# Queries grouped by DMA, two more expert blocks on ScalarE, linear attention of tiles 0 and 1 moved among the expert products

## The chip, the cores and the metric

The kernel runs on all 8 cores of one Trainium2 chip. Each core takes one sequence of 512 tokens with 128 features, all cores do the same work, and nothing is exchanged between them. The time is device microseconds of the slowest core.

TensorE (PE in the profile; PEld is its weight load) multiplies, VectorE (DVE), ScalarE (ACT) and GpSimd (POOL) do the elementwise work, and SyncE (SP) only issues DMAs. TensorE writes to PSUM, which has eight banks here: three `y_ps`, `out_ps` and `a_ps` to `d_ps` (the profile calls the last four `g_ps`).

## What is computed

The reference, cut to what matters (`x` is one sequence, `xn` its layer norm):

```python
# linear attention, 16 heads of 8
q, k, v = elu(xn @ Wq + bq) + 1, elu(xn @ Wk + bk) + 1, xn @ Wv + bv
s, z = cumulative sums over tokens of k (outer) v, and of k
values = (q . s) / (q . z + 1e-6)
lin = values @ Wo + bo

# mixture of 16 experts around a causal softmax attention, head size 64
rw = softmax over the experts with a positive logit (two best if none)     # [512, 16]
q, k, v = (sum_e rw[:, e] * (xn @ w_e) for w in (q_proj, k_proj, v_proj))   # [512, 64] each
attn = softmax(causal(q k^T / 8)) @ v
ffn = sum_e (attn * rw[:, e]) @ o_proj[e]

out = x + lin + ffn
```

## The kernel before

The 512 tokens are four tiles of 128. Every engine runs one list of steps written out by hand, in order; semaphores connect them, and an engine that waits holds all that is behind it in its list. Steps are named after what they do, with the tile as first argument.

**Expert products.** `y(i, p)` on PE makes the q, k and v products of tile i with the pair p of experts (three float16 matmuls of 384 columns, for float32 precision) in bank `y_ps[(8*i + p) % 3]`. So each block waits until the block three before it has been read. `READER` says who reads it: V is `y_add(i, p)` on DVE (scale by the routing weight and add), S is `y_scale(i, p)` on ACT (scale into `y_tmp`, or into the sum for the first), followed by `y_add(i, n)` on POOL, which adds ACT's n-th. `y_sum_v`, `y_sum_s` and `y_finish(i)` (DVE) give `qkv` of the tile.

**Softmax attention** of tile i runs over: `q_transpose`, `k_transpose` (PE), `q_high`, `k_high_part` (ACT), `q_low`, `k_low_part` (DVE), `soft_scores` (PE), `row_max` (DVE), `soft_exp` (ACT), `probs_transpose` (PE, called pt(i) below), `probs_out` (ACT), `attend` (PE), `mix(i, part)` (DVE: attention output times `rw_spread`), `mixed_high` (ACT), `mixed_low` (POOL), `add_pairs(i, part)` (PE, into `out_ps`, for tile 3 in another bank). `probs_transpose(i)` and `attend(i)` use one bank, `a_ps`, and `probs_transpose(i)` waits until `mix(i-1)` has read the attention output from it.

**Linear attention.** DVE makes q and k of all tiles (`elu`); `k_to_tokens` (PE) and `k_tokens` (ACT) turn k. `place_k` (two on ACT, two on DVE) writes `k_places`. `group_q(n)` (two on ACT, two on DVE) copies 32 rows of q into `q_groups`. `linear_scores` and `chunk_states` (PE), `mask_scores` and `mask_prefix` (DVE) follow per tile, then `la_before(i)`, `la_within(i)` (PE, together called la(i) below), which need `prefix`, `carry` and `v_blocks`. The result of tiles 0 and 1 goes to `c_ps`, that of 2 and 3 to `d_ps`. `la_guard`, `la_inverse`, `la_values` (DVE) divide; `val_transpose` (PE), `keep_values` (ACT) and `project_values` (PE) end it.

**DMAs on SP, in order:** inputs and weights; `rw_rows` to DRAM; sixteen `v_blocks` DMAs (18 KB each, 32 partitions); four `rw_spread` DMAs from `rw_rows` (512 KB each, two per half of the experts).

Before the first products PE runs `warm` matmuls. The end is `output(i)` on DVE and the store.

Of the kernel before, what the change touches and what calls it, by code (L numbers as in the profile page):

```python
# [19 lines left out]
READER = "VSSVSSVS", "VSVSVSVS", "VSVSVSVS", "VSVSVSVS"  # L20


def build(nc, x_in, gate_in, lin_in, w3_in, out_in, out):
# [29 lines left out]
    with ctx:  # L53
# [411 lines left out]
        def _(act):  # L465
# [43 lines left out]

            def group_q(n):  # L510

                act.wait_ge(q_ready, 1)
                rows = slice(C * n, C * n + C)
                a_.activation(q_groups[rows, :, n, :], q_t[rows, :].rearrange("p (c t) -> p c t", t=C),
                              ACT.Copy).then_inc(groups_s, 1)
# [966 lines left out]
```

## Time and profile before

| | us |
|---|---|
| median of 3 runs (lowest, highest) | 64.31 (63.89, 64.36) |
| the profiled execution | 64.58 |
| its span, slowest core (core 2) | 62.5 |
| spans of the other cores | 60.9 to 61.9 |
| PE, DVE, ACT, POOL busy on core 2 | 55.4, 48.4, 34.2, 41.3 |
| idle of POOL before its additions, most of it waiting for ACT | 6.7 |
| idle of ACT before its block scalings, waiting for PE | 5.4 |

The page shows busy time per engine, the span in slices, the chain of work that ended last and the costliest groups of instructions. Matmul records overlap, as they are pipelined; in the chain each counts for the time that it adds. Times below are us from the start of the span of core 2. The cores differ mainly in when the weights have landed; from the first linear score on their spans agree.

### The profile page before, as it was taken

Reading aid. Unit: us, or ns where it says so; the run is one execution under the profiler, and the core shown is the slowest. Engines: PE = TensorE matmul, PEld = TensorE weight load, DVE = VectorE, ACT = ScalarE, POOL = GpSimd, SP = SyncE. Lnnn points to the kernel's source line nnn. Section 1 sums busy time; section 2 is a strip of 40 time slices with the busy share of each in tenths; the row PEclk is TensorE's granted clock in tenths of the full one; section 3 lists DMA queues with packets and bytes.
Section 4 is the critical chain, followed back from the end, with each engine's and each line's share of the span. In section 5 each row is a group of like instructions: output and inputs, shape, how many; then the busy total and the mean of one; then the engine's idle time right before and its main releaser. Section 6 shows DMA issues by size and latency. Waiting matters only on the chain.

```text
span 62.5 us, 1746 instructions; the slowest of 8 cores (60.9 to 62.5 us)
## 1 busy us (share of the span) xinstructions
PE 55.4 (89%) x666; PEld 39.8 (64%) x666; DVE 48.4 (78%) x146; ACT 34.2 (55%) x84; POOL 41.3 (66%) x46
## 2 busy tenths in 40 slices
PE   4976999999889697975999999999999999999920
PEld 4956469347334243633967768666778789999910
DVE  2919936590889998999799999999999988538720
ACT  2510056558999568999404381769748575930000
POOL 6925974899918999199899779005798686391000
DMA  0545999982001121211152999981000000000031
GB/s 0 169 84 91 303 256 250 353 343 78 5 0 33 25 34 24 35 24 29 12 109 90 304 210 229 225 172 24 0 0 10 0 0 0 10 0 0 0 126 42
DMA packets 5527, 5.78 MB, mean 92 GB/s; under 512 B 2560, under 2 KB 3712, under 8 KB 5520
## 3 DMA queue, kind: packets, MB, share of 16 engines
q1 hardware_dynamic: 5376, 5.58, 35.1%
q8 instruction: 5, 0.08, 0.5%
q10 hardware_dynamic: 144, 0.10, 0.5%
q14 instruction: 2, 0.02, 0.1%
HBM read 5.09 MB, written 0.29 MB: 86 GB/s over the span
## 4 chain that ended last, share of the span: by engine, by line
PE 52%; DMA 17%; DVE 16%; issue 5%; SPq 4%; ACT 2%; DVEq 0%
DMA stage<-w_in 17%; PE out_ps L1316 7%; PE g_ps L1170 6%; PE y_ps L1076 5%; PE y_ps L1078 4%; PE y_ps L1077 4%; PE g_ps L1302 4%; PE g_ps L1178 4%; DVE acc_v L859 4%; PE g_ps L1326 3%; DVE q_groups L815 3%; PE g_ps L1236 2%; DVE k_t L804 2%; SPq L313 2%; DVE acc_v L855 2%
## 5 line engine op out<-in xcount | busy, mean ns | idle before, releaser
L390 POOL TENSOR_TENSOR acc_s<-acc_s,y_tmp 128x384 f32<-128x384 f32 x13 | 13.6, 1044 | 6.7 <-ACT y_tmp L545 6.1
L545 ACT ACTIVATE y_tmp<-y_ps,rw 128x192 f32<-128x192 f32 x26 | 9.3, 413 | 5.4 <-PE y_ps L1078 5.3
L1076 PE MATMUL y_ps<-w_hi,xt_hi 128*128 128x384 f16 x32 | 10.7, 335 | 1.0 <-DVE acc_v L855 0.6
L1077 PE MATMUL y_ps<-w_lo,xt_hi 128*128 128x384 f16 x32 | 10.5, 329 | 0.0
L1078 PE MATMUL y_ps<-w_hi,xt_lo 128*128 128x384 f16 x32 | 10.4, 326 | 0.0
L409 POOL TENSOR_TENSOR mixed_lo<-mixed,mixed_hi 128x512 f16<-128x512 f32 x6 | 6.9, 1159 | 2.8 <-ACT mixed_hi L567 2.8
L1088 PE MATMUL y_ps<-warm_bf 128*32 128x128 bf16 x64 | 7.9, 311 | 0.9 <-POOL warm_bf L346 0.9
L859 DVE SCALAR_TENSOR_TENSOR acc_v<-y_ps,rw,acc_v 128x192 f32<-128x192 f32 x22 | 8.1, 409 | 0.5 <-PE y_ps L1078 0.5
L1088 PEld LDWEIGHTS y_ps<-warm_bf 128*32 128x32 bf16 x64 | 6.4, 143 | 2.5 <-issue 1.6
L380 POOL TENSOR_TENSOR w_lo<-stage,w_hi 128x768 f16<-128x768 f32 x4 | 6.5, 1640 | 1.3 <-ACT w_hi L482 1.2
L1076 PEld LDWEIGHTS y_ps<-w_hi,xt_hi 128*128 128x128 f16 x32 | 3.1, 97 | 4.7 <-ACT y_tmp L545 1.8
L905 DVE TENSOR_TENSOR mixed<-rw_spread,g_ps 128x512 f32<-128x512 f32 (+1 forms) x10 | 5.3, 572 | 0.5 <-PE g_ps L1302 0.5
L1170 PE MATMUL g_ps<-q_groups,k_places 128*128 128x128 f32 x32 | 4.3, 281 | 0.7 <-DVE k_places L809 0.7
L1170 PEld LDWEIGHTS g_ps<-q_groups,k_places 128*128 128x128 f32 x32 | 3.9, 191 | 1.2 <-DVE k_places L809 1.1
L1078 PEld LDWEIGHTS y_ps<-w_hi,xt_lo 128*128 128x128 f16 x32 | 3.2, 100 | 2.2 <-issue 0.2
L482 ACT ACTIVATE w_hi<-stage 128x768 f16<-128x768 f32 x4 | 3.4, 841 | 2.1 <-DMA stage<-w_in 2.1
L1316 PE MATMUL out_ps<-eo_hi,mixed_hi 128*128 128x128 f16 x24 | 4.2, 219 | 0.0
L1316 PE MATMUL out_ps<-eo_lo,mixed_hi 128*128 128x128 f16 x24 | 4.2, 219 | 0.0
L1316 PE MATMUL out_ps<-eo_hi,mixed_lo 128*128 128x128 f16 x24 | 4.2, 219 | 0.0
L1077 PEld LDWEIGHTS y_ps<-w_lo,xt_hi 128*128 128x128 f16 x32 | 3.2, 99 | 0.9
L567 ACT ACTIVATE mixed_hi<-mixed 128x512 f16<-128x512 f32 x6 | 3.5, 626 | 0.2 <-DVE mixed L905 0.2
L545 ACT ACTIVATE acc_s<-y_ps,rw 128x192 f32<-128x192 f32 x8 | 2.9, 425 | 0.9 <-PE y_ps L1078 0.9
(171 smaller groups left out, 133.9 us busy)
## 6 DMA issues: line engine op xcount, KB each, us to landing
rw_spread<-rw_rows SPq DMA_DIRECT2D x4, 512.0 KB, 10.9
stage<-w_in SPq DMA_DIRECT2D x4, 384.0 KB, 9.4
out_pack<-out_pack_in SPq DMA_DIRECT2D x1, 776.0 KB, 11.9
v_blocks<-v_ones SPq DMA_DIRECT2D x16, 18.0 KB, 1.9
x<-x_in SPq DMA_DIRECT2D x2, 128.0 KB, 3.5
lin_pack<-lin_pack_in SPq DMA_DIRECT2D x1, 256.0 KB, 6.3
out<-out_sb SPq DMA_DIRECT2D x1, 192.0 KB, 2.1
gate_pack<-gate_pack_in ACTq DMA_DIRECT2D x1, 99.0 KB, 3.4
```

Source lines behind the costliest of these rows:

```text
L380: g.tensor_tensor(w3_lo[:, part, :], stage[:, part, :], w3_hi[:, part, :], ALU.subtract)\
L390: g.tensor_tensor(acc_s[:, i, :, :], acc_s[:, i, :, :], y_tmp[:, count % TMP, :, :], ALU.add)\
L409: g.tensor_tensor(mixed_lo[:, i, pairs, :], mixed[:, i, pairs, :], mixed_hi[:, i, pairs, :], ALU.subtract).then_inc(mixed_lo_ready, 1)
L545: a_.activation(dst, bank[:, u * W3:(u + 1) * W3], ACT.Copy, scale=rw[:, i, 2 * p + u:2 * p + u + 1]).then_inc(y_read["S"], 1)
L859: v.scalar_tensor_tensor(out=acc_v[:, i, u, :], in0=y, scalar=weight_of, in1=acc_v[:, i, u, :], op0=ALU.mult, op1=ALU.add)\
L905: v.tensor_tensor(mixed[:, i, pairs, :], rw_spread[:, pairs, i * P:(i + 1) * P], attn_ps[:, 0:P].unsqueeze(1).broadcast_to([P, n, P]), ALU ...
L1076: t_.matmul(dst, lh, rh, start=True, stop=False)
L1077: t_.matmul(dst, lh, rl, start=False, stop=False)
L1078: last = t_.matmul(dst, ll, rh, start=False, stop=True)
L1088: t_.matmul(y_ps[0][0:C, 0:P], warm_bf[:, :], warm_bf[:, 0:1].broadcast_to([P, P]), start=True, stop=True)
L1170: last = t_.matmul(tile(score_ps[i], j), k_places[:, c, :, :].rearrange("p s t -> p (s t)"), q_groups[:, c, :, :].rearrange("p g t -> p (g ...
L1316: last = t_.matmul(out_place(i), lhs[:, i, p, :], rhs[:, p, :], start=(i == 0 and p == 0 and lhs is mixed_hi and rhs is eo_hi), stop=False ...
```

## The change

- ACT reads one more block of tile 2 and one more of tile 3 (5 of 8 instead of 4), DVE fewer, with other blocks chosen.
- `group_q` is gone from ACT and DVE. Four DMAs on SP write `q_groups`, behind a quarter of the `v_blocks` DMAs; PE waits for them with `q_moved`.
- SP's order is then: half of `rw_spread`, the other twelve `v_blocks` DMAs, the other half.
- Linear attention of tiles 0 and 1 goes to `out_ps`, the bank in which `add_pairs` sums later, and stands among the expert products; `out_place` of tile 3 stays in `c_ps`.
- Every engine's list is in a new order. On ACT, `k_tokens` and both `place_k` stand ahead of `y_scale(0, 7)`, and at the end `soft_exp(3)` and `keep_values` stand behind both `mixed_high(2)`. On DVE, `mix(0)` and `mix(1)` stand between other steps than before. On PE, `add_pairs(0)` stands ahead of `attend(2)`, and `add_pairs(2)` ahead of `attend(3)`.

The diff, without declarations, the two definitions of `group_q` and the indentation of each hunk:

```diff
@@ -17,7 +17,7 @@
 NORM_EPS = 1e-12
 DEN_EPS = 1e-6
-READER = "VSSVSSVS", "VSVSVSVS", "VSVSVSVS", "VSVSVSVS"
+READER = "VSSVSSVS", "VSVSVSVS", "VSSVSSVS", "SSVSSVSV"
 def build(nc, x_in, gate_in, lin_in, w3_in, out_in, out):
...
@@ -174,7 +174,7 @@
 attn_ps = a_ps
 score_ps = (c_ps, d_ps, b_ps, a_ps)
-la_ps = (c_ps, d_ps)
+la_ps = (out_ps, d_ps)
 val_ps = b_ps
 wo_ps = d_ps
...
@@ -184,7 +184,7 @@
 def out_place(i):
-    return la_ps[0][:, 0:D] if i == NT - 1 else out_ps[:, i * D:(i + 1) * D]
+    return c_ps[:, 0:D] if i == NT - 1 else out_ps[:, i * D:(i + 1) * D]
 x_loaded = [sem(f"x_loaded{n}") for n in range(2)]
 gate_loaded = sem("gate_loaded")
...
@@ -316,21 +315,31 @@
 sp.wait_ge(rw_t_ready, 1)
 sp.dma_start(rw_rows, rw_t[:, :]).then_inc(rw_rows_stored, 16)
-sp.wait_ge(v_ready, 1)
-sp.wait_ge(v_set, 2)
-for s in range(S4):
+def move_values(s):
     for j in range(CT):
         sp.dma_start(v_blocks[C * s:C * s + C, :, j, s, :, :], v_ones[C * j:C * j + C, :, s, :, :])\
           .then_inc(v_moved, 16)
-sp.wait_ge(rw_rows_stored, 16)
-by_parity = rw_rows.rearrange("(a u) t -> u a t", u=2)
-for n in range(2):
+def spread_weights(n):
     pairs = slice(n * PAIRS // 2, (n + 1) * PAIRS // 2)
     for u in range(2):
         sp.dma_start(rw_spread[u * HD:(u + 1) * HD, pairs, :],
-                     by_parity[u:u + 1, pairs, :].broadcast_to([HD, PAIRS // 2, T]))\
-          .then_inc(rw_spread_ready[n], 16)
+                     rw_rows.rearrange("(a u) t -> u a t", u=2)[u:u + 1, pairs, :]
+                     .broadcast_to([HD, PAIRS // 2, T])).then_inc(rw_spread_ready[n], 16)
+sp.wait_ge(v_ready, 1)
+sp.wait_ge(v_set, 2)
+move_values(0)
+sp.wait_ge(q_ready, 1)
+for n in range(G):
+    rows = slice(C * n, C * n + C)
+    sp.dma_start(q_groups[rows, :, n, :], q_t[rows, :].rearrange("p (c t) -> p c t", t=C)).then_inc(q_moved, 16)
+sp.wait_ge(rw_rows_stored, 16)
+spread_weights(0)
+move_values(1)
+move_values(2)
+move_values(3)
+spread_weights(1)
 sp.wait_ge(out_ready, NT - 1)
 sp.dma_start(out[0, 0:(NT - 1) * P].rearrange("(i p) d -> p i d", p=P), out_sb[:, 0:NT - 1, :])\
...
@@ -435,29 +444,31 @@
 w3_low(3)
 y_add(0, 0)
 y_add(0, 1)
-residual()
 y_add(0, 2)
 y_add(0, 3)
+y_sum_s(0)
 add_carry(1)
 y_add(1, 0)
-y_sum_s(0)
 y_add(1, 1)
+eo_low()
 y_add(1, 2)
 y_sum_s(1)
-eo_low()
 add_carry(2)
 y_add(2, 0)
 y_add(2, 1)
 y_add(2, 2)
+y_add(2, 3)
 y_sum_s(2)
 y_add(3, 0)
 y_add(3, 1)
 y_add(3, 2)
+y_add(3, 3)
 y_sum_s(3)
 mixed_low(0, 0)
 mixed_low(0, 1)
 mixed_low(1, 0)
 mixed_low(1, 1)
+residual()
 mixed_low(2, 0)
 mixed_low(2, 1)
...
@@ -595,48 +599,48 @@
     elu_relu(1)
     y_scale(0, 4)
     y_scale(0, 5)
+    k_tokens()
+    place_k(0)
+    place_k(1)
     y_scale(0, 7)
-    k_tokens()
     y_scale(1, 1)
-    place_k(0)
     y_scale(1, 3)
-    group_q(0)
-    group_q(1)
+    eo_high()
     y_scale(1, 5)
-    place_k(1)
+    y_scale(1, 7)
     cast_masks()
-    y_scale(1, 7)
     y_scale(2, 1)
-    eo_high()
-    y_scale(2, 3)
+    y_scale(2, 2)
+    y_scale(2, 4)
+    q_high(0)
+    k_high_part(0)
     y_scale(2, 5)
-    q_high(0)
     y_scale(2, 7)
-    k_high_part(0)
+    soft_exp(0)
+    y_scale(3, 0)
     q_high(1)
+    k_high_part(1)
     y_scale(3, 1)
-    soft_exp(0)
-    k_high_part(1)
+    probs_out(0)
     y_scale(3, 3)
+    soft_exp(1)
+    y_scale(3, 4)
+    q_high(2)
     k_high_part(2)
-    probs_out(0)
-    soft_exp(1)
-    q_high(2)
-    y_scale(3, 5)
-    y_scale(3, 7)
     mixed_high(0, 0)
+    mixed_high(0, 1)
     probs_out(1)
+    y_scale(3, 6)
     soft_exp(2)
-    mixed_high(0, 1)
-    k_high_part(3)
-    q_high(3)
     mixed_high(1, 0)
     mixed_high(1, 1)
     probs_out(2)
+    q_high(3)
+    k_high_part(3)
+    mixed_high(2, 0)
+    mixed_high(2, 1)
     soft_exp(3)
     keep_values()
-    mixed_high(2, 0)
-    mixed_high(2, 1)
     probs_out(3)
 @block.vector
...
@@ -997,65 +995,61 @@
 elu(0)
 elu(1)
 y_add(0, 6)
-group_q(2)
+place_k(2)
+place_k(3)
 y_add(1, 0)
 y_sum_v(0)
 y_add(1, 2)
 y_add(1, 4)
 mask_totals()
-place_k(2)
+y_finish(0)
 y_add(1, 6)
-group_q(3)
-place_k(3)
-y_add(2, 0)
 y_sum_v(1)
 mask_scores(0)
 mask_scores(1)
-y_add(2, 2)
+y_add(2, 0)
 mask_prefix(0)
 mask_prefix(1)
-y_finish(0)
-y_add(2, 4)
+y_finish(1)
 mask_scores(2)
-y_finish(1)
+y_add(2, 3)
+mask_scores(3)
+q_low(0)
+k_low_part(0)
+mask_prefix(2)
+mask_prefix(3)
 y_add(2, 6)
-q_low(0)
 y_sum_v(2)
-mask_prefix(2)
-k_low_part(0)
-mask_scores(3)
-y_add(3, 0)
+row_max(0)
 q_low(1)
-row_max(0)
-y_finish(2)
-mask_prefix(3)
 k_low_part(1)
 y_add(3, 2)
+y_finish(2)
 row_max(1)
-y_add(3, 4)
+la_guard(0)
+mix(0, 0)
+la_inverse(0)
+mix(0, 1)
+la_values(0)
+y_add(3, 5)
+q_low(2)
 k_low_part(2)
-q_low(2)
-y_add(3, 6)
-mix(0, 0)
-mix(0, 1)
+y_add(3, 7)
 y_sum_v(3)
-la_guard(0)
 row_max(2)
-la_inverse(0)
-y_finish(3)
 mix(1, 0)
 mix(1, 1)
+y_finish(3)
 q_low(3)
 k_low_part(3)
 la_guard(1)
-la_values(0)
 la_inverse(1)
+mix(2, 0)
+la_values(1)
 row_max(3)
-la_values(1)
 invert_sums(0, 3)
-mix(2, 0)
+mix(2, 1)
 invert_sums(3, 4)
-mix(2, 1)
 add_residual()
 mix(3, 0)
 mix(3, 1)
...
@@ -1161,8 +1155,7 @@
 if i == 0:
     pe.wait_ge(places_v, 2)
     pe.wait_ge(places_s, 2)
-    pe.wait_ge(groups_v, 2)
-    pe.wait_ge(groups_s, 2)
+    pe.wait_ge(q_moved, 16 * G)
 pe.wait_ge((elu_parts, elu_parts, k_tok_ready, v_ready)[i], (2, 4, 1, 1)[i])
 for j in range(CT):
...
@@ -1209,14 +1202,13 @@
 def la_before(i):
     o = la_place(i)
-    if i % 2 == 0:
-        pe.wait_ge(qk_low_ready, 2 * (NT - 1) - 1 + i // 2)
+    pe.wait_ge(prefix_masked, i + 1)
     if i == 0:
-        pe.wait_ge(prefix_masked, NT)
-    if i == 1:
-        pe.wait_ge(carry_ready, NT - 2)
-        pe.wait_ge(prefix_masked, NT)
+        pe.wait_ge(totals_masked, 1)
+    if i > 1:
+        pe.wait_ge(carry_ready, i - 1)
+    if i == 2:
+        pe.wait_ge(qk_low_ready, 2 * (NT - 1))
     if i:
         t_.matmul(o, tile(q_t, i), carry[:, i - 1, :], start=True, stop=False,
                   skip_group_check=True)
...
@@ -1228,6 +1220,7 @@
 def la_within(i):
     o = la_place(i)
+    pe.wait_ge(score_masked, i + 1)
     if i == 0:
         pe.wait_ge(v_moved, 16 * S4 * CT)
     for n in range(G):
...
@@ -1310,7 +1303,7 @@
 pe.wait_ge(mixed_lo_ready, mixes(i) * i + part + 1)
 if i == 0 and part == 0:
     pe.wait_ge(eo_lo_ready, 1)
-    pe.wait_ge(totals_masked, 1)
+    pe.wait_ge(val_ready, 1)
 for p in pairs:
     for lhs, rhs in ((mixed_hi, eo_hi), (mixed_hi, eo_lo), (mixed_lo, eo_hi)):
         last = t_.matmul(out_place(i), lhs[:, i, p, :], rhs[:, p, :],
...
@@ -1319,9 +1312,6 @@
 else:
     pe.wait_ge(mixed_ready, 2 * i + part + 1)
-    if part == 0:
-        pe.wait_ge(val_ready, 1)
     for p in pairs:
         last = t_.matmul(out_place(i), mixed[:, i, p, :], eo[:, p, :], start=(p == 0), stop=False,
                          skip_group_check=True)
...
@@ -1363,67 +1353,67 @@
 tile_states()
 y(1, 5)
 y(1, 6)
+linear_scores(0)
+linear_scores(1)
 y(1, 7)
 y(2, 0)
-y(2, 1)
-linear_scores(0)
-linear_scores(1)
-y(2, 2)
 chunk_states(0)
 chunk_states(1)
+y(2, 1)
+linear_scores(2)
+y(2, 2)
+linear_scores(3)
 y(2, 3)
+q_transpose(0)
+k_transpose(0)
 y(2, 4)
-linear_scores(2)
-k_transpose(0)
+chunk_states(2)
 y(2, 5)
+chunk_states(3)
 y(2, 6)
-q_transpose(0)
-y(2, 7)
-chunk_states(2)
-linear_scores(3)
-q_transpose(1)
-y(3, 0)
-soft_scores(0)
-y(3, 1)
-k_transpose(1)
-chunk_states(3)
-y(3, 2)
-y(3, 3)
-y(3, 4)
-soft_scores(1)
-k_transpose(2)
-q_transpose(2)
-probs_transpose(0)
-y(3, 5)
-y(3, 6)
-attend(0)
-y(3, 7)
-soft_scores(2)
 la_before(0)
 la_within(0)
+y(2, 7)
+soft_scores(0)
 la_before(1)
 la_within(1)
+y(3, 0)
+q_transpose(1)
+k_transpose(1)
+y(3, 1)
+y(3, 2)
+probs_transpose(0)
+y(3, 3)
+soft_scores(1)
+y(3, 4)
+attend(0)
+q_transpose(2)
+k_transpose(2)
+y(3, 5)
 probs_transpose(1)
+y(3, 6)
+soft_scores(2)
+attend(1)
+y(3, 7)
 la_before(2)
 la_within(2)
-attend(1)
+probs_transpose(2)
 la_before(3)
+la_within(3)
+add_pairs(0, 0)
+add_pairs(0, 1)
+attend(2)
 q_transpose(3)
 k_transpose(3)
-la_within(3)
-add_pairs(0, 0)
-probs_transpose(2)
+add_pairs(1, 0)
 soft_scores(3)
-add_pairs(0, 1)
-attend(2)
+add_pairs(1, 1)
 val_transpose()
-add_pairs(1, 0)
-add_pairs(1, 1)
+add_pairs(2, 0)
+project_values()
+add_pairs(2, 1)
 probs_transpose(3)
-project_values()
 attend(3)
-add_pairs(2, 0)
-add_pairs(2, 1)
 add_pairs(3, 0)
 add_pairs(3, 1)
 add_pairs(3, 2)
```

## Rows read from the trace of the kernel before

**Rows 1.** Stretches, core 2: start:end, length; busy PE, PEld, DVE, ACT, POOL; clock; DMA
```profile
16.30:29.10 12.80, 10.30 (x78) 4.72 (x77) 12.07 (x26) 11.23 (x31) 9.81 (x10) 1.00 0.15 25
```

**Rows 2.** Timeline of PE: start, duration, engine, line, operation, [idle before <-releaser]
```profile
29.11 2.05 PE L1170 MATMUL g_ps<-q_groups,k_places 128*128 128x128 f32 x16 [0.67 <-DVE k_places L809]
```

**Rows 3.** Chain of waits in order of time: start, time it adds, what
```profile
40.58 0.16 PE y_ps L1078
...
43.93 0.16 PE y_ps L1078
...
44.47 0.17 PE g_ps L1225
...
46.24 0.37 PE g_ps L1295 x2
...
47.53 0.64 PE g_ps L1302 x4
...
49.16 0.40 PE g_ps L1236 x32
...
51.83 0.72 PE g_ps L1302 x6
...
52.99 1.34 PE out_ps L1316 x24
...
54.77 0.89 PE g_ps L1256 x8
55.67 0.95 PE g_ps L1302 x8
...
57.96 1.85 PE g_ps L1326 x16
```

**Rows 4.** Timeline of DVE: reads, mixes, y_finish, row maximum, values
```profile
40.25 0.56 DVE L875 TENSOR_TENSOR qkv<-sum_v,sum_s 128x384 f32<-128x384 f32 x1
...
43.71 0.74 DVE L859 SCALAR_TENSOR_TENSOR acc_v<-y_ps,rw,acc_v 128x192 f32<-128x192 f32 x2
44.37 1.27 DVE L905 TENSOR_TENSOR mixed<-rw_spread,g_ps 128x512 f32<-128x512 f32 x2
...
46.40 0.54 DVE L890 TENSOR_REDUCE neg_max<-g_ps 128x1 f32<-128x384 f32 x1
...
47.12 1.24 DVE L875 TENSOR_TENSOR qkv<-sum_v,sum_s 128x384 f32<-128x384 f32 x1
...
50.31 0.41 DVE L924 TENSOR_TENSOR val<-g_ps,den 128x256 f32<-128x256 f32 x1
```

**Rows 5.** Timeline of ACT around the turning of k
```profile
22.40 0.60 ACT L520 ACTIVATE k_tok<-g_ps 128x512 f32<-128x512 f32 x1 [1.11 <-PE g_ps L1156]
23.06 0.73 ACT L545 ACTIVATE acc_s<-y_ps,rw 128x192 f32<-128x192 f32 x2
23.68 0.72 ACT L507 ACTIVATE k_places<-k_t,gate_pack 128x512 f32<-128x512 f32 x1
```

**Rows 6.** Instructions of v_blocks: duration ns min/median/max, first and last start; landing
```profile
L323 SPq DMA_DIRECT2D v_blocks<-v_ones x16: 601/602/739, 18.5 to 28.3; - x16
...
DMA to landing us min/median/max: 1.8/1.9/2.0
```

**Rows 7.** The same of rw_spread
```profile
L331 SPq DMA_DIRECT2D rw_spread<-rw_rows x4: 616/628/1393, 29.0 to 31.0; - x4
...
DMA to landing us min/median/max: 8.4/10.9/12.7
```

**Rows 8.** Timeline of ACT near the end
```profile
51.92 0.69 ACT L573 ACTIVATE probs<-y_ps,neg_max 128x512 f32<-128x512 f32 x1 [0.72 <-DVE neg_max L890]
...
53.52 1.14 ACT L567 ACTIVATE mixed_hi<-mixed 128x512 f16<-128x512 f32 x2
54.81 0.60 ACT L578 ACTIVATE probs_t<-g_ps 128x512 f32<-128x512 f32 x1 [0.15 <-PE g_ps L1295]
```

**Rows 9.** Stretches of core 6, columns as in rows 1
```profile
8.00:12.00 4.00, 4.00 (x36) 2.85 (x36) 2.30 (x13) 3.28 (x6) 3.24 (x4) 0.50 1.02 327
```

More of the change, by code:

```diff
@@ L249, in build @@
         v_moved = sem("v_moved")
-        groups_v = sem("groups_v")
-        groups_s = sem("groups_s")
+        q_moved = sem("q_moved")
         places_v = sem("places_v")
@@ L508, in place_k @@
                               scale=place_mask[:, s:s + 1]).then_inc(places_s, 1)
[L510 to L515, printed above, removed]
             def k_tokens():
@@ L810, in place_k @@
                                 place_mask[:, s:s + 1], None, ALU.mult).then_inc(places_v, 1)
-            def group_q(n):
-                dve.wait_ge(q_ready, 1)
-                rows = slice(C * n, C * n + C)
-                v.tensor_copy(q_groups[rows, :, n, :], q_t[rows, :].rearrange("p (c t) -> p c t", t=C))\
-                 .then_inc(groups_v, 1)
             def values():
```

## The prediction

> **What bounds the kernel now.** I read the stretches first. From 16.3 to 29.1 us TensorE is busy 10.30 of 12.80 us while VectorE is busy 12.07 and ScalarE 11.23 [rows 1]: the readers of the product banks set the pace. At 29.11 the first linear-score matmul has waited 0.67 us for `k_places` [rows 2]. Then I followed the chain of waits. From 29.11 to 59.81 (57.96 + 1.85) it stays on TensorE, piece after piece without a gap [rows 2, 3]. So time can be won only in the 2.5 us idle before 29.1, and anything after that makes TensorE wait lengthens the run one for one. Last I read the timelines of VectorE and ScalarE, for durations and for who waits for whom in the new orders.
>
> **Removed.** VectorE loses its two `group_q` copies of q and two block reads of tiles 2 and 3 (43.71 to the next start at 44.37, so 0.66 each) [rows 4]; ScalarE loses two copies and gains two reads. TensorE's work is the same instruction for instruction. VectorE's relief pays only if TensorE gets ahead by it, and one of those copies lies in front of the last `k_places`.
>
> **Step 1, the linear scores start at 27.7.** y(1,2) reuses the bank of y(0,7). Before, ScalarE read y(0,7) ahead of `k_tokens` and then stood idle 1.11 us until 22.40, when k had been transposed: the bank was free by 21.3 [rows 5]. Now `k_tokens` (0.60) and two `place_k` (0.72 each) stand ahead of that read, and they start no earlier than 22.40. Records of one engine overlap by 0.1 (43.71 + 0.74 against 44.37), so the read starts at 22.40 + 0.50 + 2 x 0.61 = 24.12 and, with 0.73 for a block, frees the bank at 24.85, 3.5 us later. y(1,2) starts at 24.9, and everything TensorE has queued behind it waits with it. Then come y(1,2) to y(1,6), 5 x 0.49 (three matmuls of 0.16, [rows 3]), and `tile_states`, 0.33: 27.7. Before, y(1,7), y(2,0) and y(2,1), 1.47 us, also lay ahead of the scores: 27.7 + 1.47 = 29.2 against 29.11. The relief is spent and nothing won.
>
> **Step 2, the DMAs, hidden.** SP issues a `v_blocks` DMA every 0.65 us from 18.5 on, each landing after 1.9 [rows 6]. The four of `move_values(0)` take it to 21.1. The four new `q_groups` DMAs aren't in this trace; each moves 128-byte runs on 32 partitions. Lower bound of an issue 0.60 (`v_blocks`), upper 1.39 (the longest of `rw_spread`) [rows 6, 7]; I take 0.65, as shape and partitions are those of `v_blocks`. The last lands 1.3 after its issue ends (1.9 - 0.65): 21.1 + 2.6 + 1.3 = 25.0, at worst 21.1 + 5.6 + 1.3 = 28.0; needed at 27.7, so 0 to 0.3 us of stall. Half of `rw_spread` follows, then twelve `v_blocks` (7.8 us, issued by 33, by 36 at worst). These stand behind the first half's 1 MB, which lands 8.4 to 10.1 after issue [rows 7], so at 31.5 to 37; all values are in by 34 to 38. The second half lands by 42, at worst 46, for `mix(0,1)` at 45.3.
>
> **Step 3, TensorE up to y(3,2).** Before, 29.11 to the end of y(3,2) at 40.74 is 11.63 us [rows 3]. The new order puts the same work there, the 1.47 of step 1, and linear attention of tiles 0 and 1, 44.47 to 46.24 = 1.77. So y(3,2) ends at 27.7 + 14.87 = 42.6, `la_within(0)` is reached at 38.4 (values in by 34 to 38: covered), and the readers keep ahead of it. The closest: POOL's `eo_low` now stands ahead of tile 1's last addition, so `y_finish(1)` starts only at 34.2 and `mask_scores(3)` ends at 36.9, against `chunk_states(3)` at 37.2; and y(3,1) is read by 43.4 for y(3,4) at 43.5. The work between y(3,2) and attend(0) is 1.6: attend(0) ends at 44.2.
>
> **Step 4, first new wait: pt(1).** `probs_transpose(1)` needs both halves of `mix(0)`, since they read the bank it writes. VectorE: y(3,2) read 42.75 to 43.4, `y_finish(2)` 0.56 to 43.95, `row_max(1)` to 44.3, guard, `mix(0,0)`, inverse, `mix(0,1)` (1.27 for the two mixes, 0.36 between [rows 4]): 46.0. TensorE has only q/k transposes and y(3,5) to do, until 44.9, and y(3,6) stands behind pt(1). Before, la(0) and la(1) stood exactly here: they were the cover, and they have moved ahead. 1.1 us idle. Then `soft_scores(2)` needs `k_low_part(2)`, behind `la_values(0)` 0.33, y(3,5) 0.66 and two low parts, 0.5: 47.5. TensorE is there at 46.85: 0.65 idle. Scores 0.38, attend(1) 0.64, y(3,7) 0.49: **y(3,7) ends at 49.0** (before: 44.09).
>
> **Step 5, the serial tail.** Everything then hangs on VectorE's order, `y_add(3,7)`, `y_sum_v(3)`, `row_max(2)`, `mix(1)`, and on `mix(2)` put behind `q_low(3)`:
> - result 0.15, read 0.66, sum 0.66 (before, from 45.64, the end of the mixes, to 46.40 less a guard of 0.1), row_max(2) 0.54 - 0.1, mix(1) 1.27 [rows 4]: 52.2. TensorE has la(2) only (0.9), pt(2) waits, 2.2 us idle.
> - pt(2) 0.37, la(3) 0.9, add_pairs(0) 1.34, attend(2) 0.72, q/k transposes 0.22: 55.75 [rows 3].
> - from k transposed to `la_values` took 1.15 before (49.16 to 50.31 [rows 3, 4]), with the inverse 1.4: `mix(2,0)` starts at 57.15.
> - mix(2,0) 0.6, la_values 0.33, row_max(3) (0.54 for 384 columns, estimated 0.6 to the next start for 512), reciprocal 0.1, mix(2,1) 0.67: 59.45.
> - ScalarE, where `soft_exp(3)` and `keep_values` now stand behind `mixed_high(2,1)`: 0.57, 0.69, 0.60 [rows 8]: 61.3.
> - project_values 0.89, add_pairs(2,1) 0.67, pt(3) 0.44, probs_out(3) 0.60 and 0.1 of hand-over: 64.0.
> - attend(3) 0.95, mix(3,0) 0.45, the last 16 matmuls 1.85: **67.3**. Before, add_pairs(2) ran behind attend(3) and covered mix(3).
>
> y(3,7) to the end of TensorE is 18.3 us, of which TensorE works 12.6. The final output, store and exit took 62.5 - 59.8 = 2.7 before. Span 70.0 against 62.5: +7.5 us. The profiled execution took 64.58, 0.27 over the median; on the median 64.31 the change gives **71.8 us**.
>
> **A rule weighed.** `y_finish` took 0.56 with POOL idle and 1.24 beside POOL's `mixed_low` [rows 4]; in the new order `y_finish(2)` at 43.4 meets POOL's `y_add(3,0)` (from 43.4 on). I take 0.56, the near row being without overlap; 1.24 adds 0.7 to pt(1) and to the end, 72.5. The Trainium skill, "SBUF — State Buffer", Who interferes with whom, says VectorE and GpSimd share a port pair under an exclusive lock, so that one blocks for the other's whole instruction. By that rule `y_finish(2)` would wait out the addition, which speaks for 72.5; the two rows agree with it in direction.
>
> **Rivals.**
> - *The relief counts (faster).* VectorE was 94% busy ahead of 29.1 (12.07 of 12.80 us). If its two copies were what TensorE waited for, all 2.5 idle us could come back and the rest stay gapless: 61.8, or 63 with half of them. Against it: the held bank of y(0,7), and the tail. It decides only if y(3,7) is done by 59.8 - 18.3 = 41.5, or the tail overlaps as it did. 0.07.
> - *The tail stays gapless.* Steps 4 and 5 wrong, step 1 right: 27.7 + 1.47 is the old pace, 64.4. 0.05.
> - *Port contention*, as weighed: 72.5 to 73. 0.10.
> - *The values come late.* The twelve small DMAs wait behind 1 MB, and SP may be held back as it was on the 1.39 us issue; `la_within(0)` at 38.4 then waits 1 to 3 us and all else with it: 73 to 75. For it: the 8.4 to 12.7 us landings; against: 0 to 4 us of slack. 0.11.
> - *The clock falls.* In the tail TensorE idles up to 2.2 us at a time. Core 2 kept granted clock 1.00 (2.4 GHz) with 2.5 us idle spread over 12.8 [rows 1]; core 6 had 0.50 (1.2 GHz) from 8 to 12 us, busy 4.00 of 4.00 [rows 9]. TensorE's part of the chain in the tail is 8.4 us; half of it at 0.50 adds 4: 74 to 77. 0.08. The Trainium skill, "TensorE: Matmul & The Clock Gate", What's actually happening, says the throttled clock is the default and sustained activity releases it; by that, a tail with gaps is where it may be lost.
> - *A milder tail*, 66 to 68: 0.03. The forecast itself: 0.56.
>
> **The numbers.** Two sides may be off together: without the waits of step 4 (1.75) and with 1.7 less of a tail of 18.3 it is 68.3; with late values or port waits on top 75. Left outside: 0.07 + 0.05 + 0.03 and about 0.03 of the clock, 0.18. About 1% (0.6 us) is what a measurement here can tell from none. Faster by over 1%: 0.07; within: 0.05; slower: 0.88.
>
> **What would show it.** In the changed kernel's profile, times shifted by its own start: y(1,2) right behind ScalarE's late read of y(0,7), and the linear scores near 27.7 (step 1); no TensorE wait on DMA at the scores or at `la_within(0)` (step 2); TensorE gapless from 25 to 44.5 (step 3); waits of about 1 us ahead of pt(1) and 0.6 ahead of `soft_scores(2)` (step 4); two us ahead of pt(2), an ACT chain `mixed_high`, `soft_exp`, `keep_values` ahead of project_values, VectorE idle there, span near 70 (step 5). I am wrong if TensorE is still gapless after y(3,7), or if y(1,2) starts before ScalarE has placed k.

## The result and the profile after

The changed kernel takes **76.44 us** (median of 4 runs, 75.33 to 77.75) against 64.14 of the kernel before beside it: ratio 1.182, with a 95% interval of 1.167 to 1.197. The forecast was 71.8, range 68.3 to 75.0. "Slower" was right; the size was not, and the time lies above the range. The ratios here leave out executions in a slower state of the chip (two of these four), the medians do not. The profiled execution took 75.33; its slowest core is core 5 with 73.5 us, the others 71.3 to 73.4.

From the page (busy time, and the granted clock in 40 slices of 1.84 us):

```profile
span 73.5 us, 1751 instructions; the slowest of 8 cores (71.3 to 73.5 us)
...
PE 56.6 (77%) x666; PEld 40.3 (55%) x666; DVE 45.5 (62%) x140; ACT 34.0 (46%) x86; POOL 43.0 (58%) x48
...
PEclk9999999999996589999999999999955999999999
```

VectorE is relieved, as the change says (48.4 to 45.5 us), and no engine has become a bound: all are idle more. The new thing is in the clock row, two dips where the kernel before had none on its slowest core. The stretches of core 5 place them (columns as in [rows 1]):

```profile
22.00:24.00 2.00, 0.48 (x2) 0.28 (x3) 0.74 (x3) 2.00 (x6) 0.46 (x1) 0.70 0.43 73
24.00:26.00 2.00, 2.00 (x8) 0.88 (x6) 0.74 (x2) 0.43 (x3) 1.12 (x2) 0.50 0.40 159
26.00:28.00 2.00, 2.00 (x35) 1.25 (x34) 1.51 (x4) 1.92 (x5) 0.18 (x1) 0.95 0.81 232
...
52.00:54.00 2.00, 0.70 (x4) 0.73 (x5) 1.62 (x3) 1.82 (x4) 1.21 (x2) 0.88 0.00 0
54.00:56.00 2.00, 2.00 (x46) 1.59 (x45) 0.00 (x0) 0.49 (x1) 2.00 (x3) 0.50 0.00 0
56.00:58.00 2.00, 2.00 (x26) 2.00 (x24) 0.00 (x0) 0.00 (x0) 0.98 (x1) 0.77 0.00 0
```

A 0.50 in the clock column is the level of 1.2 GHz. Each dip begins in or right behind a wait of TensorE; from the 0.70 of the first stretch I estimate that the first one began near 22.8 us, before the wait was over at 23.52. The timelines of TensorE, SyncE, VectorE and ScalarE on core 5:

```profile
23.52 0.50 PE L1070 MATMUL y_ps<-w_hi,xt_hi 128*128 128x384 f16 x1 [1.87 <-ACT y_tmp L549]
...
27.70 1.95 PE L1163 MATMUL g_ps<-q_groups,k_places 128*128 128x128 f32 x16
...
46.58 0.41 PE L1288 MATMUL g_ps<-gate_pack,probs 128*128 128x128 f32 x2 [1.00 <-DVE mixed L903]
...
48.11 0.34 PE L1278 MATMUL g_ps<-k_high,q_halves 128*128 128x384 f16 x1 [0.64 <-DVE k_low L882]
...
53.30 0.70 PE L1288 MATMUL g_ps<-gate_pack,probs 128*128 128x128 f32 x3 [2.74 <-DVE mixed L903]
```

```profile
19.82 2.56 SPq L336 DMA_DIRECT2D q_groups<-q_t  x4
22.42 1.29 SPq L326 DMA_DIRECT2D rw_spread<-rw_rows  x2
23.75 7.58 SPq L320 DMA_DIRECT2D v_blocks<-v_ones  x12
```

```profile
43.53 1.06 DVE L873 TENSOR_TENSOR qkv<-sum_v,sum_s 128x384 f32<-128x384 f32 x1
...
50.47 1.02 DVE L864 TENSOR_TENSOR sum_v<-acc_v 128x192 f32<-128x192 f32 x1
```

```profile
21.52 1.32 ACT L518 ACTIVATE k_places<-k_t,gate_pack 128x512 f32<-128x512 f32 x2
22.74 0.72 ACT L549 ACTIVATE y_tmp<-y_ps,rw 128x192 f32<-128x192 f32 x2
```

The last row is the late read of y(0,7), the first row of TensorE the y(1,2) that waited for it. The two rows of VectorE are `y_finish(2)` and `y_sum_v(3)`. And from the chain of waits on core 5 (start, time it adds):

```profile
23.52 0.50 PE y_ps L1070
24.02 0.32 PE y_ps L1071
...
51.89 1.28 DVE mixed L903 x2
...
53.30 0.70 PE g_ps L1288 x3
...
55.60 2.09 PE out_ps L1309 x24
...
61.52 0.59 DVE mixed L903
62.13 0.63 ACT mixed_hi L571
62.76 0.67 ACT probs L577 x2
63.42 0.49 ACT val_t L534
63.96 1.16 PE g_ps L1249 x8
...
66.92 1.17 PE g_ps L1295 x8
...
68.59 2.07 PE g_ps L1316 x16
```

Two `add_pairs` parts of tile 0 take 2.09 us here and 1.34 before [rows 3]; a matmul of 384 columns adds 0.32 behind the first wait and 0.16 in the gapless stretches. In the tail the chain goes over VectorE and ScalarE, where it stayed on TensorE before.

The cores differ in when the weights land, so below every kernel is also read in two differences within a core: from VectorE's write of the routing weights (`rw`) to the first linear score (**front**), and from there to the last output (**rear**). Before: front 12.67, rear 30.73 on core 2. In the new order three expert blocks (1.47) stand behind the first score instead of ahead of it, so equal pace would be front 11.20, rear 32.20.

| | front, clock kept / fell | rear, clock kept / fell |
|---|---|---|
| after, forecast | 11.26 | 39.65 |
| after, measured | 11.34 (core 2) / 12.65 (core 5) | none kept it / 42.99 (core 5) |

### The profile page after: what moved, and what is told of

Read it like the earlier page. It is cut to its first block, busy times and chain, and to the rows that moved or that the text cites. A ratio compares the mean times of both kernels' runs of the same rounds, so it can differ in the third digit from the quotient of the medians.

```text
span 73.5 us, 1751 instructions; the slowest of 8 cores (71.3 to 73.5 us)
## 1 busy us (share of the span) xinstructions
PE 56.6 (77%) x666; PEld 40.3 (55%) x666; DVE 45.5 (62%) x140; ACT 34.0 (46%) x86; POOL 43.0 (58%) x48
## 4 chain that ended last, share of the span: by engine, by line
PE 43%; DVE 21%; DMA 12%; ACT 9%; issue 6%; SPq 4%; DVEq 0%
DMA stage<-w_in 12%; PE y_ps L1070 6%; PE g_ps L1163 5%; PE y_ps L1071 4%; PE y_ps L1072 4%; DVE mixed L903 4%; PE out_ps L1309 4%; PE g_ps L1171 3%; PE g_ps L1295 3%; DVE acc_v L857 3%; PE g_ps L1316 3%; DVE k_t L808 2%; SPq L312 2%; PE g_ps L1288 2%; PE g_ps L1249 2%
## 5 line engine op out<-in xcount | busy, mean ns | idle before, releaser
L399 POOL TENSOR_TENSOR acc_s<-acc_s,y_tmp 128x384 f32<-128x384 f32 x15 | 15.9, 1060 | 9.5 <-ACT y_tmp L549 9.0
L549 ACT ACTIVATE y_tmp<-y_ps,rw 128x192 f32<-128x192 f32 x30 | 10.8, 418 | 7.6 <-PE y_ps L1072 7.6
L857 DVE SCALAR_TENSOR_TENSOR acc_v<-y_ps,rw,acc_v 128x192 f32<-128x192 f32 x18 | 6.6, 408 | 4.8 <-PE y_ps L1072 4.8
L1082 PE MATMUL y_ps<-warm_bf 128*32 128x128 bf16 x64 | 6.7, 278 | 0.9 <-POOL warm_bf L355 0.9
L1082 PEld LDWEIGHTS y_ps<-warm_bf 128*32 128x32 bf16 x64 | 5.5, 127 | 1.7 <-POOL warm_bf L355 0.9
L1309 PE MATMUL out_ps<-eo_hi,mixed_hi 128*128 128x128 f16 x24 | 4.9, 237 | 0.9 <-POOL mixed_lo L418 0.9
L1309 PE MATMUL out_ps<-eo_lo,mixed_hi 128*128 128x128 f16 x24 | 4.9, 236 | 0.0
L1288 PE MATMUL g_ps<-gate_pack,probs 128*128 128x128 f32 x10 | 2.0, 301 | 3.7 <-DVE mixed L903 3.7
L1309 PE MATMUL out_ps<-eo_hi,mixed_lo 128*128 128x128 f16 x24 | 4.8, 235 | 0.0
L873 DVE TENSOR_TENSOR qkv<-sum_v,sum_s 128x384 f32<-128x384 f32 x4 | 3.0, 746 | 1.8 <-POOL sum_s L405 1.8
```

What stands on the lines that cost most here:

```text
L399: g.tensor_tensor(acc_s[:, i, :, :], acc_s[:, i, :, :], y_tmp[:, count % TMP, :, :], ALU.add)\
L549: a_.activation(dst, bank[:, u * W3:(u + 1) * W3], ACT.Copy, scale=rw[:, i, 2 * p + u:2 * p + u + 1]).then_inc(y_read["S"], 1)
L857: v.scalar_tensor_tensor(out=acc_v[:, i, u, :], in0=y, scalar=weight_of, in1=acc_v[:, i, u, :], op0=ALU.mult, op1=ALU.add)\
L1082: t_.matmul(y_ps[0][0:C, 0:P], warm_bf[:, :], warm_bf[:, 0:1].broadcast_to([P, P]), start=True, stop=True)
L1309: last = t_.matmul(out_place(i), lhs[:, i, p, :], rhs[:, p, :], start=(i == 0 and p == 0 and lhs is mixed_hi and rhs is eo_hi), stop=False ...
```

## The experiments

The open questions were: is the loss made of the waits that the orders put in (and which one costs what), are the clock dips a consequence of those waits, and is the DMA grouping itself good or bad. Four kernels undo parts of the changed kernel, the others do one part alone in the kernel before.

**y(0,7) read first (in the changed kernel).**

```diff
 y_scale(0, 5)
+y_scale(0, 7)
 k_tokens()
 place_k(0)
 place_k(1)
-y_scale(0, 7)
```

> The changed kernel with one step moved: on ScalarE y_scale(0, 7) stands ahead of k_tokens and both place_k again. Theory 1 (the late read of y(0,7) holds TensorE, and the granted clock falls behind that wait): y(1,2) starts about 2 us earlier against its own core's start, the clock stays 1.00 from 20 to 28 us on every core, the linear scores start 1.1 us earlier on a core that kept its clock and 2.6 us earlier on one that had lost it, and the median goes from 76.4 to between 73.8 and 75.3. Theory 2 (what follows would wait anyway, for the q_groups DMAs or for POOL's sums): the scores start no more than 0.3 us earlier and the median stays within 0.6 us of 76.4.

Measured: 74.17 us, ratio 1.158 (1.150 to 1.165). The 1.9 us wait ahead of y(1,2) is gone, and no core shows a reduced clock between 20 and 28 us (cores 0, 3 and 5 did in the changed kernel). Front is 10.61 on core 2. That is 0.73 less than where the clock was kept and 2.0 less than where it fell. It is less than the 1.9 us of wait because a smaller one appears one block later: y(1,3) waits 1.14 us for VectorE's read of y(1,0), which stands behind `place_k`. Timelines of VectorE and TensorE, core 2:

```profile
21.66 1.71 DVE L813 TENSOR_SCALAR k_places<-k_t,gate_pack 128x512 f32<-128x512 f32 x2
...
24.08 0.34 PE L1070 MATMUL y_ps<-w_hi,xt_hi 128*128 128x384 f16 x1 [1.14 <-DVE acc_v L853]
```

The same two `place_k` took 0.96 in the changed kernel, where POOL waited for the late read from 21.1 to 23.5; here POOL adds ScalarE's block beside them. In the rear, cores 2 and 6 now kept the clock throughout and took 41.48; cores 0, 5 and 7, with a dip behind pt(2)'s wait as their only one, took 42.95 to 43.02. So the late dip costs **1.5 us**. Cores 1, 3 and 4 show a dip between 60 and 66 us, where TensorE waits 0.91 us for POOL and 0.66 us for ScalarE shortly after one another; it cost 1.6 us more there, so a dip does not need a wait of 2 us in one piece.

**TensorE kept busy in the waits (in the changed kernel).** Matmuls of `warm_bf` whose output nobody reads.

```diff
 y(1, 1)
+fill(28)
 y(1, 2)
...
 la_within(2)
+fill(34)
 probs_transpose(2)
```

> The changed kernel with idle time of TensorE filled by matmuls whose result nobody reads (28 ahead of y(1,2), 34 ahead of probs_transpose(2), 128 columns each, into an unused part of a bank). They do no work for the output. Theory 1 (about 3 us of the 4.6 us by which the forecast fell short are the clock, 0.50 behind these two waits): the granted clock is 1.00 in both stretches, the blocks y(1,2) to y(1,4) take 0.49 instead of 0.96 us each, add_pairs(0) 1.34 instead of 2.09, and the median falls by 1.5 to 3.2 us to 73.2 to 74.9. Theory 2 (the clock falls whatever TensorE does there, or its fall is hidden): the clock falls at the same places and the median stays within 0.6 us of 76.4 or rises by what the added matmuls cost.

Measured: 73.36 us, ratio 1.149 (1.140 to 1.157), with all waits for other engines still there. No core has a dip in either place (cores 0 and 1 have one elsewhere in the rear); rear is 41.5 on cores 2, 3, 4, 5 and 7, 1.5 less than in the changed kernel, and 3.1 us of the median come back though nothing useful was added or reordered. Stretch of core 5 where the changed kernel had 0.50:

```profile
54.00:56.00 2.00, 2.00 (x31) 2.00 (x29) 0.00 (x0) 0.00 (x0) 2.00 (x2) 1.00 0.04 8
```

So the dips are a price of the waits, on top of the waits. Without these two the changed kernel is at 73.4, still 1.6 over the forecast.

**mix(1) ahead of the last block read (in the changed kernel).**

```diff
 k_low_part(2)
+row_max(2)
+mix(1, 0)
+mix(1, 1)
 y_add(3, 7)
 y_sum_v(3)
-row_max(2)
-mix(1, 0)
-mix(1, 1)
```

> The changed kernel with one move on VectorE: row_max(2), mix(1, 0) and mix(1, 1) stand ahead of y_add(3, 7) and y_sum_v(3). Theory 1 (probs_transpose(2) waits for VectorE's order alone): the second half of mix(1) ends about 50.2 instead of 53.2 us, TensorE's 2.7 us wait ahead of probs_transpose(2) is gone or under 0.5 us, the clock does not fall there, and the median falls by 2.5 to 4.5 us to 72 to 74. Theory 2 (the wait moves on, to soft_exp(2), or to q_low(3) and what is behind it in the tail): the wait is gone at its place, but the sum of TensorE's idle time from y(3,7) to the end falls by less than 1.5 us, and the median stays above 75.

Measured: 71.32 us, ratio 1.114 (1.110 to 1.119), a little below the range expected; rear 38.8, 4.2 less. The wait ahead of pt(2) is gone, with it the dip behind it: 2.7 and 1.5. This swap of three steps is the largest single item of the loss.

**The same, with the end in its old order.**

```diff
 PE:  la_within(3)
-add_pairs(0, 0) (0, 1), attend(2), q_transpose(3), k_transpose(3), add_pairs(1, 0), soft_scores(3),
-add_pairs(1, 1), val_transpose, add_pairs(2, 0), project_values, add_pairs(2, 1), probs_transpose(3), attend(3)
+q_transpose(3), k_transpose(3), add_pairs(0, 0), attend(2), soft_scores(3), add_pairs(0, 1), val_transpose,
+add_pairs(1, 0) (1, 1), probs_transpose(3), project_values, attend(3), add_pairs(2, 0) (2, 1)
 ACT: k_high_part(3)
-mixed_high(2, 0) (2, 1), soft_exp(3), keep_values
+soft_exp(3), keep_values, mixed_high(2, 0) (2, 1)
 DVE: la_inverse(1)
-mix(2, 0), la_values(1), row_max(3), invert_sums(0, 3), mix(2, 1), invert_sums(3, 4)
+la_values(1), row_max(3), invert_sums(0, 3), mix(2, 0), invert_sums(3, 4), mix(2, 1)
```

> As a3_mix1_first, and in addition the end is in the order of the kernel before: on TensorE attend(2) behind add_pairs(0, 0), soft_scores(3) ahead of add_pairs(0, 1), add_pairs(2) behind attend(3); on VectorE row_max(3) ahead of mix(2); on ScalarE soft_exp(3) and keep_values ahead of mixed_high(2). Theory 1 (the serial tail is a matter of order, its 18 to 21 us hold 12.6 us of TensorE work): from the end of y(3,7) to the last matmul 14 to 15.5 us instead of 21, median 69 to 71. Theory 2 (VectorE, ScalarE and POOL carry too much behind y(3,7) in any order, since three blocks more of reading lie there and tile 3's sums come late): no better than 18 us from y(3,7) to the end, median above 73.

Measured: 67.77 us, ratio 1.058 (1.053 to 1.063), again below the range expected; rear 35.8, another 3.0 less. What is left of TensorE's waits behind 42 us, core 5:

```profile
42.79 0.33 PE L1258 MATMUL g_ps<-gate_pack,qkv 128*128 128x128 f32 x1 [0.47 <-DVE qkv L873]
...
44.71 0.41 PE L1288 MATMUL g_ps<-gate_pack,probs 128*128 128x128 f32 x2 [1.00 <-DVE mixed L903]
...
46.25 0.34 PE L1278 MATMUL g_ps<-k_high,q_halves 128*128 128x384 f16 x1 [0.64 <-DVE k_low L882]
...
51.16 0.33 PE L1258 MATMUL y_ps<-gate_pack,qkv 128*128 128x128 f32 x1 [0.96 <-DVE qkv L873]
```

They sum to 3.07 and are nearly all of 35.8 - 32.2 = 3.6.

**Both (read first, and the end in its old order).**

> The changed kernel with a1_read_first and a4_tail together: y(0,7) read ahead of k_tokens, mix(1) ahead of y_add(3, 7), and the end in the order of the kernel before. Theory 1 (the waits are separate and their prices add): 67.8 less the 0.7 us by which the scores start earlier at equal clock and less the 1.2 us of the clock on the slowest cores: 65.8 to 67.0, with what is left over the kernel before being the waits ahead of probs_transpose(1), soft_scores(2) and q_transpose(3). Theory 2 (the earlier start is taken back by the readers before the end): median within 0.5 us of 67.8.

Measured: 66.44 us, ratio 1.040 (1.037 to 1.043); front 10.61, rear 35.8. The two repairs add up, and what remains over the kernel before is the 3.6 us of the rear less 0.6 in front, 3.0 (2.6 in the medians, 66.44 and 63.84).

**Linear attention of tiles 0 and 1 put back between y(3,5) and pt(1), in the kernel of both.**

```diff
 PE:  y(2, 6)
-la_before(0), la_within(0)
 y(2, 7), soft_scores(0)
-la_before(1), la_within(1)
...
 y(3, 5)
+la_before(0), la_within(0), la_before(1), la_within(1)
 probs_transpose(1)
 DVE: row_max(1)
-la_guard(0), mix(0, 0), la_inverse(0), mix(0, 1)
+mix(0, 0), mix(0, 1), la_guard(0), la_inverse(0)
```

> a5_both with linear attention of tiles 0 and 1 put back on TensorE between y(3, 5) and probs_transpose(1), still in the outputs' bank; VectorE's la_guard(0), la_inverse(0), la_values(0) stand behind mix(0). Theory 1 (the 1.77 us of this work cover mix(0), whose wait is 1.0 us there and 0.6 more ahead of soft_scores(2)): TensorE waits under 0.3 us ahead of probs_transpose(1), and the median falls from 66.4 to 64.6 to 65.4. Theory 2 (VectorE is behind by itself, whatever TensorE does meanwhile): the wait moves to soft_scores(2) and the median stays above 66.

Measured: 66.93 us, ratio 1.055 (1.044 to 1.066): no gain, and rear is 36.4, 0.6 more. The 1.0 us ahead of pt(1) is covered now, but `la_guard(0)` waits for la(1) and holds `y_add(3, 5)` and `k_low_part(2)` behind it, so that the next wait grows from 0.64 to 1.57 (TensorE, core 2):

```profile
46.28 0.34 PE L1278 MATMUL g_ps<-k_high,q_halves 128*128 128x384 f16 x1 [1.57 <-DVE k_low L882]
```

The cover alone is therefore not separable from VectorE's order.

**POOL's first addition of tile 3 held until `y_finish(2)` is done (in the kernel of both).**

```diff
+if i == 3 and n == 0:
+    pool.wait_ge(qkv_ready, 3)
```

> a5_both with one added wait: POOL's first addition of tile 3 waits until y_finish(2) is done. Theory 1 (VectorE and POOL get into each other's way where both read operands from SBUF): y_finish(2) takes 0.56 us instead of 1.06, the mixes of tile 0 end 0.5 us earlier, the wait ahead of probs_transpose(1) shrinks from 1.0 to 0.5 us, and the median falls by 0.3 to 0.6 us from 66.4. Theory 2 (y_finish(2) is long for another reason): it stays at 1.06 us and the median at 66.4 or above, as tile 3's sums come later.

Measured: 66.96 us (65.32 to 68.7), ratio 1.032 (1.019 to 1.044) against 1.040 without the hold; the intervals overlap, so the time doesn't decide. The instruction does, here `y_finish(2)` in VectorE's timelines on core 2, first without, then with the hold:

```profile
42.14 1.06 DVE L873 TENSOR_TENSOR qkv<-sum_v,sum_s 128x384 f32<-128x384 f32 x1
```

```profile
42.09 0.55 DVE L875 TENSOR_TENSOR qkv<-sum_v,sum_s 128x384 f32<-128x384 f32 x1
```

Rear goes from 35.8 to 35.3 on core 2. Not as expected, the wait ahead of pt(1) stays at 1.00; what is gone is the 0.47 us ahead of `q_transpose(2)`, which needs the result of `y_finish(2)`. TensorE and VectorE both come 0.5 us earlier to pt(1), so that wait is the same. Core 5 of this execution is its slowest by 1.9 us: the values were late there, and its clock then fell to 0.50 (TensorE; the twelve `v_blocks` issues had taken 9.66 us, against 8.39 on core 5 without the hold).

```profile
37.68 0.55 PE L1231 MATMUL out_ps<-v_blocks,scores 128*32 128x36 f32 x32 [1.24 <-DMA v_blocks<-v_ones]
```

**DMA grouping alone (in the kernel before).** `group_q` off both engines, the four `q_groups` DMAs and the new order of SP; all else as before.

```diff
-group_q(0) (1)    ACT
-group_q(2) (3)    DVE
 sp: move_values(0)
+q_groups DMAs x4
+spread_weights(0)
 move_values(1), (2), (3)
-spread_weights(0)
 spread_weights(1)
```

> The kernel before with one part of the change: q_groups by four DMAs on SP, SP's order of the change, the four group_q steps gone, all other orders as before. Theory 1 (VectorE's and ScalarE's relief is real where nothing stands in its way): the DMAs land 2 us after issue, by 25 us, the linear scores start 1.0 to 1.6 us earlier against their core's routing weights (12.67 us before), TensorE stays gapless behind them, and the median is 62.5 to 63.3 against 64.1. Theory 2 (the relief is worth nothing, as ScalarE or POOL sets the pace too, or the later v_blocks and rw_spread DMAs make a new wait): median 63.8 to 65.

Measured: **62.73 us, ratio 0.984 (0.981 to 0.987)**, 1.6% less than the kernel before (63.84 beside it) and below 1 by its whole interval. Front 11.41 (1.26 less), rear 31.11 (0.38 more). The first linear score still waits for `k_places`, but earlier and shorter (TensorE, core 2):

```profile
27.09 2.05 PE L1161 MATMUL g_ps<-q_groups,k_places 128*128 128x128 f32 x16 [0.28 <-DVE k_places L809]
```

**ScalarE's new order around k alone (in the kernel before).** `k_tokens` and both `place_k` ahead of `y_scale(0, 7)`.

> The kernel before with one part of the change: on ScalarE k_tokens, place_k(0) and place_k(1) stand ahead of y_scale(0, 7). Theory 1 (the held bank alone costs time, and its wait can cost the clock): TensorE waits 1.9 us ahead of y(1, 2), the linear scores start 0.6 to 1.4 us later against their core's routing weights (12.67 us before) where the clock holds and 1.2 us later still where it does not, TensorE is gapless from there, median 65.0 to 67.0. Theory 2 (there is slack ahead of the scores, as they wait for k_places and q_groups anyway): the scores start within 0.3 us of before and the median is 63.8 to 64.4.

Measured: 66.52 us, ratio 1.040 (1.029 to 1.051). Front 14.18 on core 0, 1.5 more, with a 1.87 us wait ahead of y(1,2); on cores 1, 2 and 4, where that wait was 2.04 us, the clock fell and front is 15.2 to 15.7. Rear is unchanged (30.72). Stretches of core 0 and of core 1:

```profile
24.00:26.00 2.00, 2.00 (x34) 1.15 (x35) 1.12 (x4) 1.38 (x5) 0.97 (x1) 1.00 0.18 28
```

```profile
24.00:26.00 2.00, 2.00 (x11) 0.71 (x13) 0.74 (x2) 0.92 (x3) 0.41 (x1) 0.50 0.19 28
```

**Linear attention of tiles 0 and 1 moved alone (in the kernel before).** Both ahead of y(3,3), in `out_ps`; `la_values(0)` behind `la_inverse(0)`.

> The kernel before with one part of the change: linear attention of tiles 0 and 1 goes to the outputs' bank and stands on TensorE ahead of y(3, 3) instead of between soft_scores(2) and probs_transpose(1); la_values(0) stands two steps earlier on VectorE. Theory 1 (those 1.77 us were the cover of mix(0), as step 4 of the prediction has it): TensorE waits 0.4 to 1.0 us ahead of probs_transpose(1), where it waited for nothing before, and the median is 64.5 to 65.2. Theory 2 (attend(0) and mix(0) simply move along and no wait appears): median 63.8 to 64.3.

Measured: 65.57 us, ratio 1.028 (1.025 to 1.031). Rear 32.32, 1.6 more; time and wait are both over the ranges expected. The moved work was the cover of pt(1) (TensorE, core 2):

```profile
46.85 0.41 PE L1295 MATMUL g_ps<-gate_pack,probs 128*128 128x128 f32 x2 [1.35 <-DVE mixed L905]
```

**Two more blocks on ScalarE alone (in the kernel before), with the fewest moves of readers that this needs.**

```diff
-READER = "VSSVSSVS", "VSVSVSVS", "VSVSVSVS", "VSVSVSVS"
+READER = "VSSVSSVS", "VSVSVSVS", "VSSVSSVS", "SSVSSVSV"
```

> The kernel before with one part of the change: READER as in the change, so that ScalarE reads one more block each of tiles 2 and 3 and POOL adds one more each, with the least change of the orders that this needs. Theory 1 (behind 29 us TensorE is the bound and readers have slack): no wait of TensorE appears and the median stays 63.8 to 64.5. Theory 2 (ScalarE and POOL are late with tile 3's sums, so y_finish(3) and all behind it come late): TensorE waits 0.5 us or more ahead of q_transpose(3) or probs_transpose(2), median 64.8 or more.

Measured: 63.99 us, ratio 1.002 (0.999 to 1.005): nothing, with front as before and rear 0.55 more (31.28), 0.34 of it a wait ahead of `soft_scores(0)`.

**DMA grouping and the readers together.**

> The kernel before with two parts of the change, b1_dma_group and b4_readers together. Theory 1 (b1's gain lies ahead of the linear scores, b4's relief of VectorE behind them, where TensorE is the bound): b1's gain and nothing more, median 62.5 to 63.0 against 62.7 for b1 and 64 for the kernel before. Theory 2 (VectorE sets the pace somewhere behind the scores once they start earlier, so the relief adds to the gain): 62.2 or less.

Measured: 63.27 us, ratio 0.993 (0.989 to 0.998), worse than the grouping alone and above both theories. Front is 11.41 as with the grouping alone, rear 31.78, 0.67 more, with a wait of 0.58 us ahead of `soft_scores(0)` that neither the grouping alone nor the kernel before has. VectorE's relief behind the first linear score buys nothing, as TensorE had no gap there to give back, and the readers' new order makes one.

## Why the prediction was right in sign and wrong in size

By its steps, on core 5, where the weights were there 1.39 us earlier than on core 2 before (`rw` at 15.05 against 16.44). So the forecast for this core is 70.0 - 1.39 = 68.6, and the miss on it is 4.9 us.

- **Step 1, half right.** y(1,2) was to start at 23.5 and started at 23.52, behind the late read. But most of the nine matmuls of y(1,2) to y(1,4) added 0.32 instead of 0.16 each (the nine took 2.93 instead of 1.47), and the scores started at 27.70 instead of 26.3: +1.4. Where the clock was kept the step holds to 0.1 (front 11.34, forecast 11.26). It is also right that nothing was won: equal pace is 11.20. What it couldn't tell is that the grouping alone wins 1.3 and that the held bank alone costs 1.5, as the two runs of the kernel before show.
- **Step 2, right for the changed kernel.** q was grouped in 2.56 us for four DMAs (0.64 each), and TensorE waited for no DMA on any core at the scores or at `la_within(0)`. The rival *The values come late* did show on one core of a faster variant, 1.24 us.
- **Step 3, right.** From the scores to the end of y(3,2) it took 14.7 without a gap, forecast 14.9.
- **Step 4, right but for one term.** Waits of 1.00 ahead of pt(1) and 0.64 ahead of `soft_scores(2)`, forecast 1.1 and 0.65, and one of 0.47 ahead of `q_transpose(2)` that the forecast did not have. The term that was mis-sized is `y_finish(2)`: taken at 0.56, measured 1.06, +0.5, which is that third wait, and the hold of POOL brought it to 0.55. Of the two prices weighed I chose the wrong one; the measured one lies between them, nearer to 1.24. That agrees with the rule named there (the Trainium skill, "SBUF — State Buffer", Who interferes with whom) in kind.
- **Step 5, right in form, too small.** y(3,7) to the end of TensorE took 70.66 - 49.67 = 21.0 against 18.3. `y_sum_v(3)` took 1.02 instead of 0.66 (+0.4), so that pt(2) waited 2.74 instead of 2.2. pt(2) to the q/k transposes took 5.23 instead of 3.55 (+1.7), with the clock at 0.50. `project_values`, attend(3) and the last 16 matmuls took 1.16, 1.17 and 2.07 instead of 0.89, 0.95 and 1.85 (+0.7): those prices came from a stream without gaps, and each now starts behind a wait. The ScalarE chain `mixed_high`, `soft_exp`, `keep_values` took 1.8 (forecast 1.86).
- **The step that failed is the clock, which the sum held at 1.00 throughout.** Every group behind the waits of steps 1 and 5 was priced at full clock, and the fall stood outside the sum, as the rival *The clock falls*, with 0.08 and priced at the tail alone. It came on every core in the tail and on three of eight in front: 1.5 and 1.3 us on core 5, 2.8 of the 4.9. The case against it rested on core 2 of before, which kept 1.00 with 2.5 us idle spread over 12.8 [rows 1]. That says nothing of 1.9 or 2.7 us in one piece, and no row that the prediction read had such a wait. That the median lies in that rival's range, 74 to 77, is luck in part: it had 4 us in the tail, where 1.5 came.
- The other 2.1 of the 4.9: 1.2 in the tail (step 5), 0.7 between the scores and the end of y(3,7), mostly `y_finish(2)`, and 0.1 each ahead of the scores and behind TensorE's end. The median lies a further 1.1 over the profiled execution. No run here takes that apart. The executions of the changed kernel spread over 75.3 to 77.8, those of the kernel before over 63.9 to 64.4, but the dips alone don't explain the spread: with mix(1) first, six of eight cores of the profiled execution had one in front, and the four executions lay within 71.1 to 71.6.

The Trainium skill ("TensorE: Matmul & The Clock Gate", What's actually happening) says that the throttled clock is the default and that sustained work releases it. That agrees with the filled variant, whose matmuls without use kept it at 1.00.

## What to carry to other kernels

Before steps are moved, list for every step on the critical engine what covers its operands' way through the others; a block of work that needs nothing (here linear attention of two tiles) is worth most right ahead of such a step. Where a reorder makes TensorE wait as long in one piece as here (1.9 to 2.7 us), take the fall of the clock behind the wait into the sum and not only among the rivals, and price groups behind a wait from rows behind waits. Test the parts of a big change alone: here one part (grouping by DMA) gained 1.6% while the whole lost 18%.
